# A decoder layer with routed experts: gated scatter-adds onto two tables, self values of four heads at once, broadcast reciprocals, and a new first pass

**Profiler page.** One profiled execution on the slowest core, in us unless ns is written; L12 is line 12 of the kernel. 1 busy time (PEld: TensorE's weight loads), 2 busy tenths in 40 slices (PEclk: granted clock), 3 DMA queues, 4 the chain that ended last, 5 costly groups with the idle time before them and its releaser, 6 DMA issues.

```text
span 1040.1 us, 18514 instructions
## 1 busy us (share of the span) xinstructions
PE 898.2 (86%) x6447; PEld 642.1 (62%) x6447; DVE 660.7 (64%) x2131; ACT 446.7 (43%) x1477; POOL 308.4 (30%) x298
## 2 busy tenths in 40 slices
PE   3798999999999999999999999999989977999600
PEld 2656676667567666766676667666656666788500
DVE  5565877587758766776776687758463744233277
ACT  0373565356445734662566256535643511223200
POOL 1440004330441226040504240432005014577701
PEclk9989999999999999999999999999899989999855
DMA  9960000100020001000100110010001044789273
GB/s 271 402 263 21 16 2 1 56 22 2 1 77 1 2 22 56 2 2 21 57 2 1 38 40 2 2 51 17 1 1 41 1 133 113 249 285 297 100 291 113
DMA packets 51384, 79.93 MB, mean 77 GB/s; under 512 B 7696, under 2 KB 40016, under 8 KB 51296
## 3 DMA queue, kind: packets, MB, share of 16 engines
q1 hardware_dynamic: 40800, 53.55, 16.0%
q0 software_dynamic: 8192, 16.82, 4.5%
q10 hardware_dynamic: 2304, 8.39, 2.2%
HBM read 43.05 MB, written 35.72 MB: 76 GB/s over the span
## 4 chain that ended last, share of the span: by engine, by line
PE 65%; DVE 13%; POOL 7%; issue 6%; DMA 4%; SPq 2%; ACT 2%; ACTq 0%; POOLq 0%; DVEq 0%
PE bank L700 7%; PE bank L755 6%; PE bank L686 6%; PE bank L744 5%; POOL by_token L1119 5%; PE bank L585 5%; PE bank L652 5%; PE bank L663 4%; PE bank L715 4%; PE bank L603 4%; PE bank L618 4%; PE bank L539 3%; PE bank L569 2%; DVE nm L1352 2%; DMA by_token<-kt,hp 2%
## 5 line engine op out<-in xcount | busy, mean ns | idle before, releaser
L959 ACT ACTIVATE prpt<-bank,nm 128x256 f32<-128x256 f32 x256 | 117.7, 472 | 106.0 <-DVE nm L1352 106.0
L950 ACT ACTIVATE prpt<-abnl,nm 128x128 f32<-128x128 f32 (+1 forms) x256 | 113.3, 444 | 21.6 <-DVE nm L1297 21.6
L1352 DVE TENSOR_REDUCE nm<-bank 128x2 f32<-128x512 f32 x128 | 82.2, 684 | 56.7 <-PE bank L700 56.7
L1078 POOL TENSOR_TENSOR rv<-va,powers 128x2 f32<-128x2 f32 x8 | 5.8, 721 | 330.9 <-DVE va L1328 330.9
L1066 POOL TENSOR_TENSOR rn<-ss,powers 128x64 f32<-128x64 f32 x8 | 84.4, 10544 | 46.8 <-DVE ss L1257 46.8
L1297 DVE CUSTOM_DVE_ANT_0 abnl<-abnl,bank,nsgn 128x128 f32<-128x128 f32 (+1 forms) x256 | 91.6, 411 | 0.9 <-issue 0.7
L1508 DVE COPY prpt<-bank 128x512 f32<-128x512 f32 x128 | 81.8, 680 | 0.0
L970 ACT ACTIVATE abnl<-bank 128x384 f32<-128x384 f32 x128 | 55.8, 488 | 57.7 <-PE bank L589 56.8
L700 PE MATMUL bank<-kt,abnl 64*128 64x256 f32 x512 | 72.6, 401 | 2.3 <-issue 1.9
L715 PE MATMUL bank<-cst,prpt 128*128 128x128 f32 x512 | 71.7, 280 | 0.9
L715 PEld LDWEIGHTS bank<-cst,prpt 128*128 128x128 f32 x512 | 54.7, 141 | 24.5 <-ACT prpt L959 16.5
(11 more groups left out here) (204 smaller groups left out, 1831.9 us busy)
## 6 DMA issues: line engine op xcount, KB each, us to landing
slots<-zero SPq DMA_DIRECT2D x16, 512.0 KB, 6.4
by_token<-zero SPq DMA_DIRECT2D x16, 512.0 KB, 6.5
prpt<-wgu SPq DMA_DIRECT2D x32, 256.0 KB, 3.1
stage<-wdn SPq DMA_DIRECT2D x32, 128.0 KB, 3.5
abnl<-slots SPq DMA_DIRECT2D x16, 256.0 KB, 3.6
wall_s<-slots SPq DMA_DIRECT2D x16, 256.0 KB, 4.5
prpt<-by_token ACTq DMA_DIRECT2D x8, 512.0 KB, 5.3
ct<-ctxT SPq DMA_DIRECT2D x16, 192.0 KB
```

Of the source, the lines that this page charges most:

```text
L950: ins = nc.scalar.activation(pr[:, h % RING, cols], nl[:, h % RING, cols], ACT.Exp, bias=nm[:, h % RING, j:j + 1], scale=-1.0, accum_out=r ...
L959: ins = nc.scalar.activation(pr[:, h % RING, j * T:(j + 1) * T], o[:, j * T:(j + 1) * T], ACT.Exp, bias=nm2[:, h % RING, j:j + 1], scale=1 ...
L1352: nc.vector.tensor_reduce(nm2[:, h % RING, :], bank[u.a_bank("s", h)][:, :].rearrange("p (j t) -> p j t", j=TT), X, ALU.max, negate=True). ...
```

**Starting point.**

- median of three runs: 1039.63 us
- the profiled execution: 1042.0 us, its span 1040.1 us
- mean granted clock of TensorE: 0.957
- busy: PE, DVE, ACT, POOL: 898.2, 660.7, 446.7, 308.4 us
- chain of waits: PE, DVE, POOL, DMA: 65%, 13%, 7%, 4% of the span
- stretch 100 to 200 us: PE, DVE busy: 95.6, 71.5 us
- stretch 890 to 990 us: PE, DVE, POOL busy: 86.5, 29.9, 70.1 us
- stretch 990 to 1040 us: PE, DVE, POOL busy: 0.0, 38.0, 4.6 us
- scatters by token (L1119): 64, mean 974 ns each
- self values (L618) on the chain around 70 us: 0.77 us for one pair of heads

**Reference program.**

```python
x = layernorm(x + self_attention(x))          # bias = |rd_M . Jw| * bias_scale, causal
x = layernorm(x + cross_attention(x, ctx))    # 16 heads of 64
# the experts, x as (2048, 256)
probs = softmax(x @ gate_w.T)
topk_w, topk_idx = top_k(probs, 4);  topk_w /= sum(topk_w)
buf = zeros(E, C + 1, h).at[e_s, slot].set(x[t_s])
expert_out = (silu(g) * u) @ w_down           # g, u = split(buf[:, :C] @ w_gate_up)
gate = where(pos < C, w_s, 0.0)
routed = zeros_like(x).at[t_s].add(expert_out[e_s, slot] * gate)
out = layernorm(x + routed + silu_and_mul(x @ shared_w_gate_up) @ shared_w_down)
```

**Modification.**

- The result rows of an expert are multiplied by their gates as ScalarE takes them out of PSUM, and GpSimd scatters them with an add into one of two tables of one row per token (even experts into the first, odd into the second). The first table starts as the base with the shared expert's part, the second as zeros. The scatter of expert e waits for that of expert e-2. Each slot's owner entry now holds the token and the gate.
- The combining reads both tables whole and adds them, two tiles of four on VectorE and two on TensorE; ScalarE applies the normalization.
- The self values are computed for four heads together every second slot, at the slot's start, and the heads' order is changed to fit.
- The reciprocals of the softmax sums are written directly in the spread shape of 128x512, in self- and cross-attention, in place of a small reciprocal and a copy.
- The first pass: input and line weights are loaded first, preparation comes later, the square root is taken on ScalarE with a reciprocal on VectorE, the sign masks are made on ScalarE, and the keys of batch 0 move from the lead pass into the self part of the first pass.

```diff
     if lead:
-        return ([("gl", 0), ("proj", 0), ("proj", 1), ("take_gl", 0), ("lines", 0), ("lines", 1), ("lines", 2), ("norms", 0),
-                 ("take_proj", 0), ("take_proj", 1), ("vproj", 0)] + [("keys", c) for c in range(2)] +
-                [("take_v", 0), ("outer", 0), ("outer", 1), ("stage", 0), ("moment", 0), ("take_moment", 0),
-                 ("moment", 1), ("take_moment", 1)])
+        return [("gl", 0), ("vproj", 0), ("take_gl", 0), ("lines", 0), ("lines", 1), ("lines", 2), ("norms", 0), ("prep", 0),
+                ("take_v", 0), ("proj", 0), ("outer", 0), ("outer", 1), ("stage", 0), ("take_proj", 0), ("moment", 0),
+                ("take_moment", 0), ("proj", 1), ("take_proj", 1), ("moment", 1), ("take_moment", 1), ("prep", 1)]
...
+        if not cross_part:
+            steps += {2: [("keys", 0)], 4: [("keys", 1)]}.get(n, [])
...
                 def values(n):
-                    for m in (n, n + 1):
+                    for m in range(n, n + 4):
                         (vec_took if m % 2 else act_took)("pt", m)
...
-                        for m in (n, n + 1):
+                        for m in range(n, n + 4):
                             h = HEAD[m]
...
                     elif name == "self":
+                        if n >= 3 and n % 2:
+                            values(2 * n - 6)
                         if n < PAIRS:
                             scores(n)
                         if 1 <= n <= PAIRS:
                             turn(2 * n - 2)
                             turn(2 * n - 1)
-                        if n >= 2:
-                            values(2 * n - 4)
...
                 def sums():
-                    s_next(nc.vector.reciprocal(ri[:, :, :], rs[:, :, :]))
-                    nc.vector.tensor_copy(rib[:, :, :].rearrange("p j (h d) -> p (j h) d", d=DH),
-                                          ri[:, :, :].rearrange("p j h -> p (j h)").unsqueeze(2).to_broadcast(
-                                              [P, TT * H, DH])).then_inc(sums_ready, 1)
+                    nc.vector.reciprocal(rib[:, :, :].rearrange("p j (h d) -> p (j h) d", d=DH),
+                                         rs[:, :, :].rearrange("p j h -> p (j h)").unsqueeze(2).to_broadcast(
+                                             [P, TT * H, DH])).then_inc(sums_ready, 1)
...
                 def sums2(g):
-                    x_next(nc.vector.reciprocal(ri2[:, :, hs], rs2[:, :, hs]))
-                    nc.vector.tensor_copy(rib2[:, :, :].rearrange("p j (h d) -> p j h d", d=XD),
-                                          ri2[:, :, hs].unsqueeze(3).to_broadcast([P, TT, 4, XD])
-                                          ).then_inc(sums2_ready, 1)
+                    nc.vector.reciprocal(rib2[:, :, :].rearrange("p j (h d) -> p j h d", d=XD),
+                                         rs2[:, :, hs].unsqueeze(3).to_broadcast([P, TT, 4, XD])
+                                         ).then_inc(sums2_ready, 1)
...
                 for s in range(NE):
-                    pool.wait_ge(ye_done, e0 + (s + 3))
+                    e = e0 + s
+                    if e == 0:
+                        pool.wait_ge(based, 16 * B)
+                    if e < 4:
+                        pool.wait_ge(gated, e + 1)
+                    else:
+                        pool.wait_ge(ye_done, e + 3)
+                    if e >= 2:
+                        pool.wait_ge(ye_stored[(e - 2) % 4], 32 * ((e - 2) // 4 + 1))
...
                         pool.indirect_dma_start(
-                            out=by_token[:, :],
-                            out_offset=bass.IndirectOffsetOnAxis(ap=own_now[:, 2 * s + c:2 * s + c + 1], axis=0),
-                            in_=ye[:, s % 4, c, :], in_offset=None).then_inc(ye_stored[s % 4], 16)
+                            out=total[e % 2],
+                            out_offset=bass.IndirectOffsetOnAxis(ap=own_i[:, 2 * e + c:2 * e + c + 1], axis=0),
+                            in_=ye[:, s % 4, c, :], in_offset=None, compute_op=ALU.add).then_inc(ye_stored[s % 4], 16)
...
             def add_up(r):
-                for k in range(K):
-                    for s in range(NC):
-                        t = NC * r + s
...
-                        nc.vector.scalar_tensor_tensor(
-                            out=acc[:, r % 2, s, :], in0=gr[t % (2 * NC)][:, k, :],
-                            scalar=gates_flat[:, t * K + k:t * K + k + 1], in1=prev,
-                            op0=ALU.mult, op1=ALU.add).then_inc(fin_step, 1)
+                for s in range(2):
+                    t = NC * r + s
+                    tt(acc[:, r % 2, s, :], in_a[t], in_b[t], ALU.add).then_inc(fin_step, 1)
```

More of the change, by code:

```diff
@@ L61 @@
          "end": (False, True, True, False), "last": (False, True, False, False)}
-HEAD = [8 * a + 4 * b + 2 * c + d for a in range(2) for b in range(2) for d in range(2) for c in range(2)]
+PAIR = [4 * a + 2 * b + d for a in range(2) for d in range(2) for b in range(2)]
+HEAD = [4 * (q // 2) + 2 * f + q % 2 for q in PAIR for f in range(2)]
 def schedule(kind):
@@ L232, in build @@
         slots = nc.dram_tensor("slots", [SLOTS + N * K, D], F32, kind="Internal").ap()
-        owners = nc.dram_tensor("owners", [SLOTS + N * K, 1], F32, kind="Internal").ap()
-        by_token = nc.dram_tensor("by_token", [SLOTS + N * K, D], F32, kind="Internal").ap()
+        owners = nc.dram_tensor("owners", [SLOTS + N * K, 2], F32, kind="Internal").ap()
+        total = [nc.dram_tensor(f"total{w}", [N + SLOTS, D], F32, kind="Internal").ap() for w in range(2)]
         cst = sb("cst", [P, 3 * P + E + TT * K])
@@ L314, in build @@
         before = sb("before", [P, E], BF16)
-        ps, vd, fl, fd, ids = (sb(n, [P, TT * K]) for n in ("ps", "vd", "fl", "fd", "ids"))
+        ps, vd, fl, fd = (sb(n, [P, TT * K]) for n in ("ps", "vd", "fl", "fd"))
+        own_row = sb("own_row", [P, TT * K, 2])
         spare = sb("spare", [P, TT * K])
@@ L320, in build @@
         base_all = sb("base_all", [P, B, TT, D])
[L321 removed]
         NS = SLOTS // P
[L324 to L326 removed]
+        own_s = y1[:, :, :].rearrange("p j n -> p (j n)")[0:NS, 0:2 * P]
+        hp_flat = hp[:, :, :].rearrange("p k e -> p (k e)")
+        own_i, own_g = hp_flat[:, 0:NS].bitcast(U32), hp_flat[:, NS:2 * NS]
+        own_in = hot[:, :, :].rearrange("p k e -> p (k e)")[0:NS, 0:P]
+        own_new = hp_flat[0:NS, 0:2 * P]
         NE = 8
@@ L340, in build @@
         NC = 4
[L341 to L347, removed]
+        ROUNDS, COMBINE_STEPS = N // P // NC, 2 + 2 * NC
+        in_a = [prpt[:, t * D:(t + 1) * D] for t in range(N // P)]
+        in_b = [abnl[:, t * D:(t + 1) * D] if t < 12 else
+                wall_s[:, :, :].rearrange("p k n -> p (k n)")[:, (t - 12) * D:(t - 11) * D] for t in range(N // P)]
+        acc = v2[:, :, :].rearrange("p j (s n) -> p j s n", s=NC)
+        st3, mv3, va3, rv3, nm3 = (sb("st3", [P, N // P, 6]), sb("mv3", [P, N // P, 2]), sb("va3", [P, N // P]),
+                                   sb("rv3", [P, N // P]), sb("nm3", [P, N // P]))
         loaded, loaded2, zeroed = sem("loaded"), sem("loaded2"), sem("zeroed")
         prepared, prepared2, pooled = sem("prepared"), sem("prepared2"), sem("pooled")
-        setup = sem("setup")
+        setup, lines_in, masks_ready = sem("setup"), sem("lines_in"), sem("masks_ready")
         xt_loaded, xr_loaded, ctx_loaded = sem("xt_loaded"), sem("xr_loaded"), sem("ctx_loaded")
@@ L377, in build @@
         ye_ready, ye_done, ye_stored = sem("ye_ready"), sem("ye_done"), [sem(f"ye_stored{s}") for s in range(4)]
-        own_loaded, own_turned, own_ready, own_step = (sem("own_loaded"), sem("own_turned"), sem("own_ready"),
-                                                       sem("own_step"))
-        gathered = [sem(f"gathered{s}") for s in range(2 * NC)]
+        own_loaded, own_turned, own_ready = sem("own_loaded"), sem("own_turned"), sem("own_ready")
+        own_read, own_made, owners_known = sem("own_read"), sem("own_made"), sem("owners_known")
+        based, gated = sem("based"), sem("gated")
+        a_loaded = [sem(f"a_loaded{c}") for c in range(ROUNDS)]
+        b_loaded = [sem(f"b_loaded{c}") for c in range(ROUNDS)]
         var_ready, rstd_ready = sem("var_ready"), sem("rstd_ready")
-        yo_ready, fin_step = sem("yo_ready"), sem("fin_step")
-        stored = [sem(f"stored{s}") for s in range(2 * NC)]
+        summed, scale_ready = sem("summed"), sem("scale_ready")
+        yo_ready, fin_step, stored = sem("yo_ready"), sem("fin_step"), sem("stored")
         def by_pairs(p, at, size, c):
@@ L440, in _ @@
                              zero[:, :]).then_inc(zeroed, 16)
[L442 to L445, removed]
+            for c in range(N // (P * rows)):
+                sp.dma_start(total[1][c * P * rows:(c + 1) * P * rows, :].rearrange("(p r) n -> p (r n)", p=P),
+                             zero[:, :]).then_inc(zeroed, 16)
+            sp.wait_ge(own_made, 2)
```

(157 more changed lines are left out.)

109 lines of the change are left out of this document (49 added, 60 removed).

**Effect.** The edit cost 14.3% of the run time.

The kernel after took 1188.45 us (median of four runs, 1184.99 to 1194.13), the kernel before 1039.64 us beside it: a ratio of 1.1432, 95% interval 1.1386 to 1.1479. It is 149 us slower. The profiled execution has a span of 1183.1 us against 1040.1 us, and a mean granted clock of TensorE of 0.907 against 0.957.

What follows compares the result with a forecast made beforehand. The prediction took TensorE to bound the eight batches, with VectorE almost level in cross-attention. Its terms, +70 +6 -10 -12 +12 -29 = +37 us, gave 1077 us, range 1025 to 1105 us.

Steps and rivals of the forecast that it cites:

- The price of a wide reciprocal: Softmax sums in cross-attention: a reciprocal writing 512 elements takes 3.45 us, 2.8 us more than small reciprocal and copy.
- The other side: Reciprocal cost doesn't grow so with elements at this width; the 76 us fall away, near 1001 us; faster 0.17.
- The place of the reciprocal's price: Cross-attention: after 0.6 us of VectorE slack, 2.2 us left per group, times four groups and eight batches: +70 us.
- the self parts: Self-attention: the single reciprocal of 512 elements mostly finds idle time, +6 us.
- The experts: Experts' scatters: each waits for the addition two experts back, and adding reads the table too; +12 us.
- The combining: Last landing to the end: reading 4 MB instead of 8 with half the arithmetic takes about 23 us, not 52: -29.
- Four self heads at once: Self values: halving 0.77 us per pair saves about 3 us a batch, missing cover takes half: -12 us.
- The first pass: Lead: line work starts early and the keys move behind it, but must still be computed: -10 us.

**Why the prediction was wrong.**

The forecast was 1077 us, a loss of 37 us; the measured loss is 149 us. The direction and its cause were right, the size was not. Of the 112 us between the two, 49 are a fall of TensorE's clock that the sum had no term for, some 24 the reciprocals at full clock, 26 the experts and 8 the first pass; the rest are some us in the self values and around the last batch.

**The main cause.** The change writes the reciprocals of the softmax sums directly in their spread shape of 128x512. With only that undone in the changed kernel, the time is 1039.66 us instead of 1188.45; with only that done in the kernel before, it is 1184.92 us instead of 1040.05. The wide reciprocals cost some 145 to 149 us, and everything else in the change comes to nothing net. VectorE takes 3.34 us for each, and TensorE stands still for it.

**The price of a wide reciprocal: right.** It was estimated at 3.45 us from the small ones of 8 and 32 elements and measured 3.34 us. From 8 to 512 elements that is (3341 - 192) / 504 = 6.2 ns for each element. The other side that the prediction weighed, a cost that hardly grows with the elements and a time near 1001 us, falls with this number. The Trainium skill, "VectorE: DVE Perf Modes", section "Walkthrough: the 8-slice pipeline in each mode", says that the reciprocal is an iterative divide with a repeat count of 8. No run here shows the eight steps themselves. What the trace shows is that the reciprocal of 128x512 takes 7 times as long as a copy of that shape (0.46 us), and 4.9 times as long as a two-operand operation of that shape with one operand in PSUM (0.68 us).

**The clock: the largest step that failed, a term left out.** In the kernel after, TensorE stands still 2.2 to 2.5 us in each group of four cross-attention heads, and behind many of these waits its granted clock is 0.50: eight products of 1.01 us then take 1.91. With idle products put into the waits, and nothing else changed but the order of two waits, the kernel took 1139.61 us instead of 1188.45, and the granted clock of the batches went from 0.93 to 1.00. So the clock is 49 us of the loss, a third of it. The forecast had no term for it. The trace before showed what was at stake: from 102 to 200 us TensorE was busy for 93.6 of the 98 us, at a clock of 1.00.

**The place of the reciprocal's price: mis-sized.** The forecast set VectorE's idle time in a group (0.60 us of 6.64) against the reciprocal's extra 2.8 us and kept 2.2 us a group, 70 us in all, with 6 us for the self parts, whose reciprocal was taken to find mostly idle time. But those 0.60 us were no slack. They are VectorE's wait for the next scores, and TensorE can't compute these before it has turned the reciprocal, since the kernel gives it the turning first. In the kernel after, the idle time is still 0.55 us: the group went from 6.64 to 9.22 us at full clock, 2.6 us more, nearly all of what VectorE's work grew. The self part's reciprocal, in its turn, stands on the chain with 3.27 us, and the stretch behind it grew from 31.7 to 34.2 us, 2.5 us where 0.75 us was forecast. A batch became 12.6 us longer (109.7 us with the idle products, against 97.2 with small reciprocals). Eight batches make about 100 us, as measured, where 76 were forecast.

**The experts: right direction, a third of the size.** +12 us were forecast, +38 us measured. The forecast looked for the cost in the wait for the scatter two experts back and in the landing. These count little: the waits cost 3.8 us of GpSimd's idle time, and the last landing took 4.6 us more than before. The adding scatter takes GpSimd 1.55 us to issue where the plain one takes 0.97, and GpSimd's issue paces the experts. With the small reciprocals and plain scatters the kernel took 1008.56 us instead of 1039.66: the adding itself costs 31 us. In the two traces the stretch from the first scatter to the last landing is 30.5 us shorter without it.

The waits themselves should stay: the Trainium skill, "DMA: Bandwidth & Descriptors", section "Rules for kernel authors", says that an accumulating DMA reads its destination and writes it later, and that another write in between is lost. A kernel without them was not tried; that they are cheap here is shown by the trace, 0.6 us of idle time before the 64 issues and 3.2 us before the small operations that lead them.

**The combining: right.** -29 us were forecast, -28.8 us measured.

**Four self heads at once: about right, not shown apart.** -12 us were forecast; with small reciprocals put back, a batch is 1.1 us shorter than before, which is 9 us over eight. The change to the self values was not tried alone.

**The first pass: forecast too high.** -10 us were forecast. With small reciprocals the first self part's reciprocal started at 79.4 us instead of 81.6, only 2.2 us earlier. TensorE's line work did begin at 4.3 us instead of 15.8. But the chain of waits still runs through a DMA transfer, which lands at 29.8 us where the last weights landed at 28.3 before, so of the early start little was left by then. Besides, the two key projections take 5.03 and 4.53 us of the chain inside the self part, where they took 4.57 and 2.86 us ahead of it, and the granted clock from 20 to 45 us was 0.80 against 0.93. Which of these took most of the gain was not tried apart.

Without the wide reciprocals the terms are -2 (first pass), -8 (seven batches), +2 (last batch to first scatter), +36 (experts) and -29 us (combining), together -1, as measured: the experts' dearer scatters use up what the combining and the shorter batches save.

**What to carry to other kernels.**

Price an operation by the elements that it writes: a broadcast input makes an expensive operation run once for every copy, so do the reciprocal on the few distinct values and spread the result with a copy. Before idle time is counted as slack, see what it waits for: where two engines hand work to each other round after round, that wait moves along with a longer instruction, and nearly the whole extra time is added to each round (2.6 us a group here). Price the other engine's wait as well, since TensorE's clock can fall behind it (49 us here). Where a change moves additions into a DMA, look at what the issuing engine pays for each one before looking at bandwidth or landing.

**What the runs showed of the hardware.**

- An adding indirect scatter of 128 rows of 1 KB took GpSimd 1.55 us to issue, a plain one 0.97 us; the landing took 4.5 against 3.6 us (medians, with and without adding in otherwise equal kernels).
- With waits of 2.2 to 2.5 us in each group of 9.2 to 10.8 us, the mean granted clock of the batches was 0.93; with the wait cut to about 0.5 us by idle products it was 1.00, and the kernel was 49 us faster for doing more work.
- A reciprocal on VectorE (f32, 128 partitions) took 0.192 us for 8 elements per partition, 0.347 us for 32 and 3.34 us for 512; a copy of 512 from the same kind of broadcast input took 0.46 us.
